# Attention: statistics and expert sums of a batch at the end of VectorE's step before, the power first in GpSimd's step

**Profile.** How to read it: one execution, slowest core, us unless ns; L and a number is a source line. 1 busy time by engine, 2 the same in 40 slices (tenths; PEclk the granted TensorE clock), 3 DMA queues, 4 the chain that set the end, 5 groups by cost and what they waited for, 6 DMA issues and landing times. The chain is left out here.

```text
span 2256.5 us, 41638 instructions
## 1 busy us (share of the span) xinstructions
PE 1785.9 (79%) x12330; PEld 1476.5 (65%) x12330; DVE 1662.7 (74%) x3870; ACT 1137.7 (50%) x2912; POOL 974.2 (43%) x1161
## 2 busy tenths in 40 slices
PE   3999476766988879788587888278888688888999
PEld 1777465654666679688355555178887566657998
DVE  1555799985999868544588888467777599977776
ACT  1333477773666644355355555233333366665555
POOL 0000132322665547300477775467776366642221
PEclk8999689996999989999699999689999899998999
DMA  5000980002000012344200000000000100000000
GB/s 177 1 0 0 335 313 0 0 0 70 1 0 0 0 57 76 104 150 141 74 28 28 27 27 15 19 1 0 0 0 1 38 1 0 0 0 11 19 23 24
DMA packets 90076, 99.42 MB, mean 44 GB/s; under 512 B 6177, under 2 KB 85109, under 8 KB 89973
## 3 DMA queue, kind: packets, MB, share of 16 engines
q1 hardware_dynamic: 83829, 81.38, 10.9%
q0 software_dynamic: 6144, 16.79, 2.3%
HBM read 39.95 MB, written 58.20 MB: 43 GB/s over the span
## 5 line engine op out<-in xcount | busy, mean ns | idle before, releaser
L1379 POOL TENSOR_TENSOR L_prob<-L_raw,L_inv 128x512 f32<-128x512 f32 x192 | 206.2, 1074 | 233.2 <-DVE L_inv L1177 232.6
L1293 ACT ACTIVATE L_pt<-ps 128x512 f32<-128x512 f32 x192 | 114.7, 597 | 150.4 <-PE ps L1014 146.1
L1160 DVE TENSOR_REDUCE L_neg_max<-ps 128x8 f32<-128x616 f32 x192 | 152.4, 794 | 46.7 <-PE ps L998 46.2
L84 PE MATMUL ps<-L3f_xt_hi,L3f_w_hi 128*128 128x256 f32 x512 | 149.4, 292 | 5.5 <-DVE L3f_w_lo L1436 5.5
L2208 ACT ACTIVATE L3f_act<-ps,expert_b 128x256 f32<-128x256 f32 x256 | 107.3, 470 | 91.3 <-PE ps L84 91.3
L1270 ACT ACTIVATE L_raw<-ps,L_neg_max 128x77 f32<-128x77 f32 x384 | 118.6, 337 | 55.6 <-DVE L_neg_max L1160 55.3
L84 PE MATMUL ps<-L3f_xt_lo,L3f_w_hi 128*128 128x256 f32 x512 | 145.5, 284 | 0.0
L84 PE MATMUL ps<-L3f_xt_hi,L3f_w_lo 128*128 128x256 f32 x512 | 145.4, 284 | 0.0
L1390 POOL DMA_INDIRECT w_ffn<-slots,slot_at x64 | 64.3, 1004 | 163.1 <-POOLq L135 152.3
L1014 PE MATMUL ps<-ident,L_prob 128*128 128x128 f32 x768 | 129.0, 292 | 2.5 <-ACT L_pt L1296 2.5
L768 POOL TENSOR_TENSOR L0f_hq<-L0f_h_magic,L0f_magic 128x1024 bf16<-128x1024 f32 x32 | 60.6, 1893 | 143.6 <-ACT L0f_h_magic L715 143.6
(11 more groups left out here) (395 smaller groups left out, 6411.5 us busy)
## 6 DMA issues: line engine op xcount, KB each, us to landing
slots<-zero_rows SPq DMA_DIRECT2D x6, 5760.0 KB, 35.8
w_ffn<-slots SPq DMA_DIRECT2D x39, 256.0 KB, 2.7
slots<-w_ffn SPq DMA_DIRECT2D x39, 256.0 KB, 2.2
x_resid<-in_x SPq DMA_DIRECT2D x1, 4096.0 KB, 17.1
out_x<-x_resid SPq DMA_DIRECT2D x16, 256.0 KB, 2.1
w_ffn<-in_w_t SPq DMA_DIRECT2D x2, 1024.0 KB, 8.9
w_ffn<-in_expert_w SPq DMA_DIRECT2D x2, 1024.0 KB, 6.4
ctx_t<-in_ctx_t SPq DMA_DIRECT2D x1, 1232.0 KB, 5.5
```

The lines of the kernel that those rows point to most:

```text
L84: last = pe.matmul(out, lhs[a], rhs[b], start=start and i == 0, stop=stop and i == 2)
L1160: v.tensor_reduce(nm, sc, X_AXIS, ALU.max, negate=True).then_inc(maxed, 1)
L1293: a.activation(pt[:, m, :, t * P:(t + 1) * P], c.ps[:, PT_BANK + n % 2, :].rearrange("p (i s) -> p i s", i=NP), ACT.Copy).then_inc(pt_done, 1)
L1379: g_.tensor_tensor(prob[:, n, 0:HC * C64].rearrange("p (h s) -> p h s", s=C64), src[:, :, 0:C64], by.broadcast_to([P, HC, C64]), ALU.mult)
```

**Old kernel.**

- time, median of 3: 2257.06 us
- profiled execution: its time / its span: 2258.25 / 2256.5 us
- TensorE (PE) busy: 1785.9 us, 79%
- VectorE (DVE) busy: 1662.7 us, 74%
- ScalarE (ACT) busy: 1137.7 us, 50%
- GpSimd (POOL) busy: 974.2 us, 43%
- within L1, 592 to 820 us: PE / DVE / POOL busy, granted clock: 193.27 / 193.43 / 125.93 us of 228, 0.96
- within L2, 1150 to 1366 us: the same: 173.21 / 184.37 / 152.06 us of 216, 0.94
- within L3, 1810 to 2000 us: the same: 168.51 / 177.04 / 115.98 us of 190, 1.00

**Computes.**

```python
x = x + _L1_xattn_ref(_layernorm(x, axis=-1), ctx_1024, ctx_1024, ...)
x = x + _L1_ffn_ref(_layernorm(x, axis=-1), ...)       # top-2 of 8 experts, just before L2
x = x + _L2_xattn_ref(_layernorm(x, axis=-1), ctx_1024, ctx_1024, mask_1x1xSxS2_ik1, ...)
x = x + _L2_ffn_ref(_layernorm(x, axis=-1), ...)
x = x + _L3_xattn_ref(_layernorm(x, axis=-1), ctx_1024, ctx_1024, ...)

# inside each of the three attentions
Q = (x_q @ W_Q + b_Q).reshape(B, L, H, dk).transpose(0, 2, 1, 3)
scores = jnp.einsum('bhld,bhsd->bhls', Q, K) / jnp.sqrt(jnp.float32(dk))
attn = jax.nn.softmax(scores, axis=-1)
ctx = jnp.einsum('bhls,bhsd->bhld', attn, V)
out = ctx @ W_O + b_O
```

**Change tried.** In VectorE's step the expert sums and the statistics go from the middle (for batch b+2) to the end (for batch b+3), and the normalised x takes their place after the sums of unit 3. The first batch's are done ahead of the keys. GpSimd raises to the power as the first thing in its step, and gathers one batch further ahead, two batches before its first step. VectorE's steps are written out in all three attentions. The orders on TensorE and ScalarE stay.

```diff
--- before.py
+++ after.py
@@ -1196,6 +1196,13 @@
                                                ALU.mult, ALU.add).then_inc(combined, 1)
                 apart(v, c, combined, upto(b, CH))
 
+            def prepare(b, p):
+
+                if exists(b):
+                    if combines:
+                        combine(b, p)
+                    norm.dve_stats(v, b, p)
+
             def step(b, p):
                 e, f, q, g = b - 1, b + 1, 1 - p, b + 2
                 if exists(e):
@@ -1205,9 +1212,7 @@
                 if exists(b):
                     sums(b, p, 3)
                 if exists(g):
-                    if combines:
-                        combine(g, p)
-                    norm.dve_stats(v, g, p)
+                    norm.dve_xn(v, g, p, lambda v: v.wait_ge(norm.turned, upto(b, 1)))
                 if exists(f):
                     max_shift(f, q, 1)
                 if exists(e):
@@ -1216,8 +1221,6 @@
                     v.tensor_tensor(rows, rows, c.ps[:, O_BANK, :].rearrange("p (t d) -> p t d", t=TB), ALU.add).then_inc(x_done, 1)
                 if exists(f):
                     sums(f, q, 0)
-                if exists(g):
-                    norm.dve_xn(v, g, p, lambda v: v.wait_ge(norm.turned, upto(b, 1)))
                 if exists(f):
                     max_shift(f, q, 2)
                     keep_tail(f, q)
@@ -1232,17 +1235,16 @@
                     sums(f, q, 2)
                 if exists(g):
                     q_low(g, p)
-
+                prepare(b + 3, q)
+
+            prepare(0, 0)
             keys_low(0, KC)
             step(-LEAD, 0)
             for i in range(2):
                 v.memset(v64[:, i, :, :], 0.0).then_inc(v64_zero, 1)
             keys_low(KC, NW)
-            if combines:
-                for b in range(1 - LEAD, B + TAIL):
-                    step(b, b % 2)
-            else:
-                batches(v, step, LEAD - 1, TAIL)
+            for b in range(1 - LEAD, B + TAIL):
+                step(b, b % 2)
 
         @block.scalar
         def _(a):
@@ -1391,32 +1393,33 @@
 
             def step(b, p):
                 f, q, g = b + 1, 1 - p, b + 2
-                if exists(b):
-                    scale(b, p, 3)
                 if exists(g):
                     norm.pool_rstd(g_, g, p)
+                if exists(b):
+                    scale(b, p, 3)
                 if exists(f):
                     scale(f, q, 0)
                 if combines:
-                    gather(b + 3, 0)
+                    gather(b + 4, 0)
                 if exists(g):
                     diag(g, p)
                 if combines:
-                    gather(b + 3, 1)
+                    gather(b + 4, 1)
                 if exists(f):
                     scale(f, q, 1)
                 if combines:
-                    gather(b + 3, 2)
+                    gather(b + 4, 2)
                 if exists(g):
                     repeat(g, p)
                 if combines:
-                    gather(b + 3, 3)
+                    gather(b + 4, 3)
                 if exists(f):
                     scale(f, q, 2)
 
             if combines:
-                for i in range(CH):
-                    gather(0, i)
+                for b in range(2):
+                    for i in range(CH):
+                        gather(b, i)
                 for b in range(-LEAD, B + TAIL):
                     step(b, b % 2)
             else:
```

More of the change, by code:

```diff
@@ L1393, in step @@
                 f, q, g = b + 1, 1 - p, b + 2
+                if exists(g):
+                    norm.pool_rstd(g_, g, p)
                 if exists(b):
                     scale(b, p, 3)
-                if exists(g):
-                    norm.pool_rstd(g_, g, p)
                 if exists(f):
```

**Forecast.** The prediction took VectorE as nearly full with TensorE close behind in L1 and L3, and TensorE as waiting for ln_xn in L2. 2257 + 6 - 6 = 2257, rounded up to 2258 us; 8 in 10 between 2238 and 2274.

**Outcome.** Change in run time: +0.23%.

The changed kernel took 2263.41 us (median of 11 runs, 2258.8 to 2266.26) against 2257.13 us of the kernel before beside it: a ratio of 1.0023, 95% interval 1.0013 to 1.0032. It is slower by 0.23%. The profiled execution is the longest of the 11: it took 2266.26 us, and its span, 2264.5 us, is 8.0 us longer than that of the kernel before.

The account below looks back on a forecast made before the run.

Parts of the forecast that it names:

- as likely faster as slower: Whole kernel: faster by over 0.3% 0.33, within 0.3% 0.33, slower 0.34.
- TensorE's loop in L1 and L3 was to become 15.2 us: First and third attention: 14.79 - 0.25 + 0.7 = 15.2 us against about 15.0, 0.2 lost in each of 30 steps, +6 us.
- The wait for the normalised x (ln_xn): TensorE in the first and third attention: 0.25 us of a 14.79 us step, taken away by the change.
- The projection's delay: First and third attention: projection starts 1.9 us after q_low, not 1.16, as statistics come before o_low; 0.7 us later.
- Straight-line code on VectorE was to give little back: First and third attention: written-out VectorE steps gain little, since VectorE no longer sets the pace; no size given.
- In L2 sums and statistics were to take 3.2 us: Second attention: the projection starts 3.8 us after q_low, some 2.3 to 2.6 us later than before.
- The idle stretch of TensorE was to move in front of the projection: Second attention: the 2.4 us ln_xn wait goes, the projection waits instead, the clock falls as before; a wash in time.
- The earlier gathers were to save the waits on DMA: Gathers issued earlier save the few waits on DMA, about 6 us.
- If the clock stayed up in L2: Second attention, strongest way to a clear gain: each of 16 steps saves another 1 us, time 2242 us.

**Why the prediction was right in its number and wrong in its terms.**

The forecast was 2258 us (2238 to 2274), as likely faster as slower; measured were 2263.41 us, 0.23% above the kernel before. That the number came out is luck: the sum had L1 and L3 together 6 us slower and they were 7 us faster, and it had L2 6 us faster and it was 19 us slower. The main cause of that small loss is TensorE's clock in the second attention. With 16 matmuls that nobody reads put before each of its projections the changed kernel took 2238.64 us, 25 us less, at a granted clock of 1.00 in place of 0.91 in that layer; the kernel before, with its own wait (for the normalised x) filled in the same way, went through that layer in the same 258.1 us. Unfilled they need 286.0 and 267.0 us. The 19.0 us that the change loses there are thus what the low clock takes, together with what hangs on it. That holds for the two kernels as built: in the filled kernel before the sums still waited 0.57 to 1.13 us a step for the gathered rows, which the change fetches earlier, so what the order by itself is worth at a full clock is not shown. Two gains hide part of that loss: L1 and L3 became 7 us shorter, and 3.8 us more came outside the three layers, part of it within the spread of the traces.

Step by step:

- **TensorE's loop in L1 and L3 was to become 15.2 us, a loss of 6 us, because statistics come ahead of the projection.** Wrong in sign for the whole change. Steps fell from a mean of 15.02 us to 14.82. The wait for the normalised x (ln_xn) that the change removes was sized at 0.25 us from one step; in the next step it was 0.71, and the steps alternated between 14.79 and 15.25 us. The projection's delay was sized at 0.7 us more and was 0.48 (1.16 to 1.64 us after the end of q_low, VectorE's last part of the queries). For the order by itself the sign was right: against the old order with the same code written out, 14.68 us a step, it costs 0.15 us, where 0.2 were forecast.
- **Straight-line code on VectorE was to give little back.** This is the step that failed in L1 and L3. With VectorE's steps written out and every order left as it was, the kernel took 0.997 of the time of the kernel before, and L1 212.3 us and L3 211.8 from first to last residual add (216.3 and 214.9 before); the whole change takes 212.1 and 211.8. The long step of each pair was a matter of the loop on VectorE, whose late ln_xn TensorE waited for.
- **In L2 sums and statistics were to take 3.2 us, so that the projection starts 3.8 us after q_low.** Mis-sized: it starts 5.1 us after. The 1.9 us for the sums came from a short case (2.4 on the mean before), and after the change they took 3.4, since at the end of the step they stand beside GpSimd's last gather and scaling. With the gathers of 14 batches left out they took 1.8 us and a step 1.2 us less. That the two engines hold each other up fits the Trainium skill, "SBUF — State Buffer", section "SBUF: two separate sides": a VectorE instruction with two inputs from SBUF and a GpSimd instruction that reads SBUF exclude each other, and the one that comes second waits for the whole of the other. The trace agrees as far as it shows it: one sum of 0.43 to 0.48 us took 1.90 beside the gather's issue and the scaling.
- **The idle stretch of TensorE was to move in front of the projection, the clock to fall there as it did before, and the time of L2 to stay.** The place was right, and that the two waits weigh the same was the step that failed in L2. Before, 8 of 13 steps of L2 had the lower clock behind the 2.2 to 2.8 us wait; after, with 3.4 us of idle time, all 13 had it, and the projection's matmuls start 0.21 us apart in place of 0.12. The length of the wait alone does not settle it: with the gathers left out it was 1.8 us, and 11 of 13 steps had the lower clock; why it falls more often there stays open. The step also grows by more than the slow matmuls, because the sums and GpSimd's work come together: with the wait filled the sums took 2.05 us. Of the 2.3 us between the filled and the unfilled step 1.6 lie between the projection and the turn of x, where the clock was low, and 0.7 ahead of the projection, where the sums are; the removal of the gathers alone gave 1.2.
- **The earlier gathers were to save the waits on DMA, about 6 us.** No row of the prediction gives that size. The waits were 8.9 us in six steps before, 5.3 of them at the start of the layer; after, that one is left, with 7.1 us. So no more than the 3.6 us of the other five could be saved, and no saving can be told apart from the rest.
- **If the clock stayed up in L2, the time was to be 2242 us.** This was named as the strongest way to a gain, and it is what the changed kernel did with the wait filled: 2238.64 us. The mechanism was right, and the kernel as changed did not meet its condition.

On the clock the Trainium skill, "TensorE: Matmul & The Clock Gate", section "Part 1: The HAM clock gate (the "warmup" mystery)", says that throttling is the default state and that activity releases it, between 1.2 and 2.4 GHz. The granted clock of 0.91 against 1.00 with the wait filled agrees.

That the order itself is worth nothing over the whole of L1 and L3 rests on two profiled executions whose layers agree within 0.3 us. The kernel with the new order in L1 and L3 and the old one in L2 (0.9937 of the time before) is faster than the one with straight-line code alone (0.997), although L1, L2 and L3 take equal times in both traces. Two pieces of 2.8 us each make up most of the difference. One lies ahead of L1 (the first residual add at 574.70 and 577.55 us), within the spread of kernels that are alike as far as that. The other lies ahead of the first residual add of L3: 56.78 us after the last add of the layer before, against 59.61. Its cause stays open; the kernel before took 56.96 there.

**What to carry to other kernels.**

Moving work off one wait of TensorE moves the idle time to where the work now stands; the step gains only if the total idle time falls, and it can lose if the clock goes down behind the new wait more often than behind the old. Before weighing two orders, look at whether the granted clock is the same in both, and fill the wait with matmuls that nobody reads: that told here that the loss came with the clock, and it gave the fastest kernel of this study. A wait must be read over several steps when the loop has two steps in its body, and a loop that is written out at the same time as its order is changed should be timed by itself.

**What the runs showed of the hardware.**

- In the changed kernel with o_low, on which the projection waits, put ahead of the expert sums, after nearly equal waits of TensorE (2.88 and 2.94 us), the same eight matmuls took 2.97 us in one step and 1.99 in another: whether the granted clock falls behind such a wait differs from step to step. A wait of 1.8 us brought it down in 11 of 13 steps in one kernel, waits of 2.2 to 2.8 us in 8 of 13 in another. Some 2 us of matmuls in the wait (2.28 and 1.75 us) kept it at 1.00 from 1150 to 1366 us in L2, in both orders, though about 0.5 and 1.0 to 1.3 us of the wait were left idle.
- A loop of two steps on VectorE cost about 0.34 us a step against the same instructions written out (15.02 against 14.68 us in L1), through ln_xn coming later: TensorE waited for it 0.71 and 0.25 us in turn, and without the loop 0.18 and less than 0.1.
- One VectorE sum of 128x256 (two operands from SBUF) took 1.90 us beside GpSimd's gather issue and scaling, and about 0.45 alone.
